# The mask of the context scores: added by VectorE in PSUM instead of by TensorE

## The chip, the core and the metric

The kernel runs on one core of a Trainium2 chip. The metric is the device time of one execution in microseconds (us), as the median of several runs. TensorE is called PE here, VectorE DVE, ScalarE ACT and GpSimd POOL, as in the profile; SP issues most of the DMAs.

## What is computed

One decoder layer over x of shape (2, 1024, 256): gated linear attention, a cross attention over selected context rows, and a causal attention with a mixture of experts, each with a residual and a layer norm. The change touches the cross attention alone. Cut to that part, the reference is

```
q = (x_q @ W_q.T).reshape(b, nq, H, HD)                  # H = 16 heads, HD = 16
c_kv = x_kv @ W_kv_down.T                                # x_kv: 64 context rows per batch
c_sel = c_kv[arange(b)[:, None, None], indices]          # 64 indices per query, of 64 rows
kv = (c_sel @ W_kv_up.T).reshape(b, nq, K, 2, H, HD)
scores = einsum('bqhd,bqkhd->bqkh', q, k) * SCALE
attn = softmax(scores, axis=2)
out = einsum('bqkh,bqkhd->bqhd', attn, v).reshape(b, nq, d)
x = layernorm(x + out @ W_out.T)
```

Each query picks 64 of only 64 context rows, with repeats. The kernel therefore doesn't gather. It counts how often a query picks each row, takes the logarithm of the count (a very negative number where the count is zero), and adds it to that query's scores against all 64 rows. This logarithm is "the mask" below; it is the tile L, one row of 64 values for each query and the same for all 16 heads.

## The kernel before

The 2048 tokens are four blocks of 512, and a block is four tiles of 128 tokens. `cross_blocks` holds the stage, between 182 us and 315 us of the span. Its engines each run an order written out by hand, tied by semaphores: S1, S2, S3 are counted up by PE, V1 to V4 by DVE, A1 to A3 by ACT.

For one tile, `scores(m, t)` on PE makes the scores of 16 heads against 64 context rows, 1024 values per token, in two PSUM banks: twelve matmuls of 256 columns (L1177, high and low parts of both operands), then two matmuls of 512 columns of the identity against Lr, a copy of L in the matmul's type (L1182). Tiles 0 and 2 use banks 0 and 1, tiles 1 and 3 banks 2 and 3. `maximum(m, t)` on DVE (L1374) takes the largest score of each head and writes it, negated, into the tile aug beside the mask. When all four tiles are there, `turn_aug` (L1188) transposes aug on PE, ACT and DVE split it into high and low parts (L1299, L1378), and `exps` (L1203, L1207) computes the scores once more in transposed form, this time with mask and maximum added by a matmul with augT. `exps` doesn't use the scores in PSUM; those serve the maximum alone. Then come the exponentials on ACT (L1303), `values` (L1220, L1226) on PE, `divide` on DVE (L1381, L1384, L1387) and the output projection `wout` (L122).

The loop over m works on two blocks at a time. PE's order in step m is: exps(m, 0), the queries of m + 1, values(m, 0), exps(m, 1), scores(m+1, 0), scores(m+1, 1), values(m, 1), scores(m+1, 2), scores(m+1, 3), the first half of wout(m), turn_aug(m+1), the second half of wout(m), the transposes of X for m + 2. DVE's order is: q_parts(m+1), divide(m, 0), maximum(m+1, 0), maximum(m+1, 1), divide(m, 1), maximum(m+1, 2), maximum(m+1, 3), the normed rows of m - 1 (in step 0 a part of the weights instead), augTlo(m+1), x_parts(m+2), residual(m). In step m = 2 DVE has a few operations of the next stage in between: f_stats ahead of divide(2, 0), and f_scale ahead of maximum(3, 2). The scores of block 0 are made ahead of the loop, between parts of the stage before.

Four waits matter here. scores(m, 2) and scores(m, 3) wait for the maximum of the tile whose banks they take over. maximum waits for S1 of its tile. The first half of wout waits for divide(m, 1). turn_aug waits for the last of the four maxima.

Of the kernel before, what the change touches and what calls it, by code (L numbers as in the profile page):

```python
# [13 lines left out]
F32R = mybir.dt.float32r  # L14
BF16 = mybir.dt.bfloat16
I32 = mybir.dt.int32
ALU = mybir.AluOpType
ACT = mybir.ActivationFunctionType
AX = mybir.AxisListType

P = 128
B = 2
T = 1024
N = B * T
D = 256
KD = D // P
H = 16
# [6 lines left out]
TB = BLK // P  # L34
NCTX = 64
# [7 lines left out]
HG = P // HD  # L43
# [18 lines left out]
class Kernel:  # L62
# [5 lines left out]
    def sb(self, ctx, name, shape, dt=F32, side=None):  # L68
        return ctx.enter_context(self.nc.sbuf_tensor(name, shape, dt, side=side))
# [967 lines left out]
    def cross_steps(self):  # L1037

        self.c_cnt = self.steps("cc_pe2", ["turn"])
        self.s_kblk = self.sem("cb_klo")  # L1040
        self.VL, self.AL = self.steps("cc_dve2", ["least", "none", "L"]), self.steps("cc_act2", ["ln"])
        self.VC, self.AC = self.steps("cb_const", ["Whi", "Wlo", "ident"]), self.steps("cb_const2", ["Khi", "L"])
        self.S1 = self.steps("cb_pe1", ["turn", "q"] + [f"s{t}" for t in range(TB)] + ["aug"])
        self.S2, self.S3 = self.steps("cb_pe2", [f"e{k}" for k in range(H // 2)]), self.steps("cb_pe3", ["pv0", "pv1", "wo"])
        self.A1 = self.steps("cb_act1", ["xT1", "q1", "augThi"])
        self.A2 = self.steps("cb_act2", [f"p{k}" for k in range(H // 2)])
        self.A3 = self.steps("cb_act3", ["sd"])
        self.V1 = self.steps("cb_dve1", ["xT0", "xTlo0", "xTlo1", "q0", "qlo0", "qlo1", "L"] + [f"m{t}" for t in range(TB)] + ["augTlo"])
        self.V2 = self.steps("cb_dve2", ["rs0", "o0", "rs1", "o1"])
        self.V3 = self.steps("cb_dve3", ["y", "stats", "stats_mv"])  # L1050
        self.V4 = self.steps("cb_dve4", ["rstd", "out"])
        part = lambda n: [self.vparts[:, u, n, :].rearrange("p (k n) -> p k n", k=KD) for u in range(2)]
        self.xT, self.qT0, self.cWq = part(0), part(1), self.Wgp
        self.cK = [x[:, :, :].rearrange("p k n -> p (k n)").rearrange("p (b k h c) -> p b k h c", b=B, k=KD, h=HG) for x in self.XTp]
        self.c_passes = ((0, 0), (1, 0), (0, 1))
# [43 lines left out]
    def cross_blocks(self, c):  # L1099


        nc, PS, X, L, ident = self.nc, self.PS, self.X, self.L, self.ident
        sb = lambda n, s, dt=F32: self.sb(c, n, s, dt)
        parts = lambda name, shape: [sb(name + n, shape, F32R) for n in ("_hi", "_lo")]
        aug = sb("aug", [P, TB, P])
        qT, augT = [self.qT0, parts("qT1", [P, KD, BLK])], [parts(f"augT{p}", [P, BLK]) for p in range(2)]
        K, Lr, identr = self.cK, sb("c_Lr", [P, B, T // P, NCTX], F32R), self.identr_c
        pr = sb("pr", [P, H // 2, BLK])

        rs, oT = (self.Kblk[:, x, :, :, :].rearrange("p k h c -> p k (h c)") for x in range(2))  # L1110
# [13 lines left out]
        s_cnt, VL, AL, VC, AC = self.c_cnt, self.VL, self.AL, self.VC, self.AC  # L1124
        S1, S2, S3, A1, A2, A3, V1, V2, V3, V4 = self.S1, self.S2, self.S3, self.A1, self.A2, self.A3, self.V1, self.V2, self.V3, self.V4
        s_banks = lambda t: PS[:, 2 * (t % 2):2 * (t % 2) + 2, :]
        where = lambda m: (m // 2, m % 2 * TB)
# [3 lines left out]
        with nc.Block() as block:  # L1131
# [25 lines left out]
            def _(e):  # L1157
# [7 lines left out]
                def scores(m, t):  # L1165
                    b, tile0 = where(m)
                    e.wait_ge(V1.sem, V1.at(f"m{t - 2}" if t >= 2 else "qlo1", m))
                    e.wait_ge(A1.sem, A1.at("q1", m))
                    if m and t == 1:
                        e.wait_ge(A2.sem, A2.at(f"p{NP_ - 1}", m - 1))  # L1170
                    bank = [PS[:, 2 * (t % 2) + g, :] for g in range(KD)]

                    for n, (u, v) in enumerate(PASSES):
                        for g in range(KD):
                            for r in range(2):
                                R, heads = slice(64 * r, 64 * r + 64), slice(4 * r, 4 * r + 4)
                                e.matmul(bank[r][:, g * 4 * NCTX:(g + 1) * 4 * NCTX], qT[m % 2][u][R, g, t * P:(t + 1) * P],  # L1177
                                         K[v][R, b, g, heads, :].rearrange("p h c -> p (h c)"), start=n == 0 and g == 0, stop=False, skip_group_check=True)
                    if m == 0 and t == 0:
                        e.wait_ge(AC.sem, AC.at("L"))  # L1180
                    for g in range(KD):
                        last = e.matmul(bank[g], identr[:, :], Lr[:, b, tile0 + t, :].unsqueeze(1).broadcast_to((P, HG, NCTX)),  # L1182
                                        start=False, stop=True, skip_group_check=True)
                    last.then_inc(S1.sem, 1)
                def turn_aug(m):
                    e.wait_ge(V1.sem, V1.at(f"m{TB - 1}", m))
# [51 lines left out]
                for t in range(TB):  # L1238
                    scores(0, t)
# [24 lines left out]
                m = NB - 1  # L1264
# [22 lines left out]
            @block.scalar  # L1287
            def _(e):
                e.sem_inc(A2.sem, 1)
                e.sem_inc(A3.sem, 1)  # L1290
                e.sem_inc(self.FA.sem, 1)
                e.sem_inc(self.FD.sem, 1)
                def xT1(m):
                    self.c_x1(e, m)
                def q1(m):
                    self.c_q1(e, m, qT[m % 2][0], 0)
                def augThi(m):
                    e.wait_ge(S1.sem, S1.at("aug", m))
                    e.activation(augT[m % 2][0][:, :], PS[:, 2, :], ACT.Copy).then_inc(A1.sem, 1)  # L1299
                def exps(m, ks):  # L1300
                    for k in ks:
                        e.wait_ge(S2.sem, S2.at(f"e{k}", m))
                        e.activation(pr[:, k, :], PS[:, EB[k % 4], :], ACT.Exp).then_inc(A2.sem, 1)  # L1303
                def deviation(m):
                    self.norm_sd(e, A3, V3, m, mv[m % 2], sd[m % 2])
                for m in range(2, NB):
                    e.sem_inc(self.OA[m].sem, 1)
                self.out_square(e, 2)
                e.wait_ge(VL.sem, VL.at("L"))
                e.activation(Lr[:, :, :, :], L[:, :, :, :], ACT.Copy).then_inc(AC.sem, 1)  # L1310
                self.out_root(e, 2)
                self.out_square(e, 3)
                self.out_copy(e, 2, G3)
                self.out_root(e, 3)
                self.out_copy(e, 3, G3)
                augThi(0)
                self.out_deviation(e, 2)
                xT1(1)
                self.out_rows(e, 2, G2)
                self.out_deviation(e, 3)  # L1320
                for m in range(NB - 1):
                    exps(m, range(4))
                    q1(m + 1)
                    exps(m, range(4, NP_))
                    if m:
                        deviation(m - 1)
                    if m == 2:
                        self.f_deviation(e, 0)
                        self.f_normed(e, 0)
                    if m == 0:  # L1330
                        self.f_weights_hi(e)
                    augThi(m + 1)
                    if m + 2 < NB:
                        xT1(m + 2)
                m = NB - 1
                exps(m, range(4))
                self.f_half(e, 0, 0, (0, 1))
                self.f_half(e, 0, 1, (0, 1))
                exps(m, range(4, NP_))
                deviation(m - 1)  # L1340
                self.f_deviation(e, 1)
                self.f_hi(e, 0, 0, (2, 3))
                self.f_normed(e, 1)
                self.f_hi(e, 0, 1, (0, 1))
                self.f_values_copy(e, 0, (2, 3))
                self.f_half(e, 1, 0, (4, 5))
                self.f_half(e, 1, 1, (4, 5))
                self.f_deviation(e, 2)
                self.f_normed(e, 2)
                self.f_hi(e, 1, 0, (2, 3))  # L1350
                deviation(m)
                self.f_hi(e, 1, 1, (0, 1))
                self.f_deviation(e, 3)
                self.f_values_copy(e, 1, (2, 3))
                self.f_half(e, 2, 0, (4, 5))
                self.f_half(e, 2, 1, (4, 5))
            @block.vector
            def _(e):
# [10 lines left out]
                def q_parts(m):  # L1369
                    self.c_q_parts(e, m, *qT[m % 2], 0)  # L1370
                    mask(m)
                def maximum(m, t):
                    e.wait_ge(S1.sem, S1.at(f"s{t}", m))
                    e.tensor_reduce(aug[:, t, NCTX:NCTX + H], s_banks(t).rearrange("p b (h c) -> p (b h) c", c=NCTX),  # L1374
                                    AX.X, ALU.max, negate=True).then_inc(V1.sem, 1)
                def augTlo(m):
# [65 lines left out]
                m = NB - 1  # L1442
# [1448 lines left out]
```

## Time and profile before

| what | us |
|---|---|
| median of three runs | 1339.21 |
| the three runs | 1335.25, 1339.21, 1340.29 |
| the profiled execution, its own time | 1337.06 |
| its span | 1335.3 |
| PE busy | 1253.5 (94%) |
| DVE busy | 935.5 (70%) |
| ACT busy | 634.7 (48%) |

The span is the time between the first and the last instruction; the execution's own time is 1.8 us more. The profile page gives busy time and share per engine for the whole span. Since the stages differ, this document reads stretches: the windows view gives each engine's busy time in a stretch that one names, and its columns are the stretch, its length, the busy time of PE, PE's weight loads, DVE, ACT and POOL with their instructions in brackets, the granted clock of PE (1.00 is 2.4 GHz, 0.50 is 1.2 GHz), the DMA engines' busy share and GB/s; the timeline lists instructions in order of time, neighbours of a kind merged (x2, x12), with the idle time ahead and who ended it in brackets; the waits view sums those brackets. "DVE aug<-PS" is a DVE instruction that reads PSUM and writes aug.

### The profile page before, as it was taken

What the parts mean: (1) busy time and instruction counts of PE and PEld (TensorE: products, weight loads), DVE (VectorE), ACT (ScalarE), POOL (GpSimd) and SP (SyncE); (2) the same over time, 40 slices, a digit from 0 to 9 for tenths busy, and PEclk for the clock granted to TensorE, in tenths of its full rate; (3) what the DMA queues carried; (4) which work ended last, traced back from release to release, by engine and by line L of the source; (5) the groups of instructions that cost most, each with busy time, mean ns of one, the idle gap of its engine ahead of it and who ended that gap; (6) DMA issues with size and microseconds to landing.
All of it is one profiled execution on the core that took longest, in us unless ns stands there. A gap on an engine that the chain in (4) does not pass through costs nothing.

```text
span 1335.3 us, 19380 instructions
## 1 busy us (share of the span) xinstructions
PE 1253.5 (94%) x7674; PEld 936.4 (70%) x7674; DVE 935.5 (70%) x1437; ACT 634.7 (48%) x954; POOL 251.8 (19%) x275
## 2 busy tenths in 40 slices
PE   8676779998999999999999999999999999999997
PEld 6333557677655555568878888888888888888886
DVE  6998967876998999667677565555556556465657
ACT  6798534464477888863343333323323233233233
POOL 5779830005133333110000000000000000000000
PEclk9888899998999999999999999999999999999999
DMA  8665000015512122121000121101102011010001
GB/s 224 153 132 119 20 18 20 1 64 169 143 51 60 50 68 83 33 65 47 17 16 2 32 72 33 56 15 43 45 13 67 21 33 56 11 47 9 1 17 48
DMA packets 44939, 72.59 MB, mean 54 GB/s; under 512 B 10064, under 2 KB 27136, under 8 KB 44848
## 3 DMA queue, kind: packets, MB, share of 16 engines
q1 hardware_dynamic: 39664, 60.45, 16.5%
q0 software_dynamic: 3648, 10.09, 2.7%
q8 instruction: 61, 1.00, 0.3%
q10 hardware_dynamic: 1536, 0.81, 0.2%
q14 instruction: 30, 0.25, 0.1%
HBM read 43.73 MB, written 10.55 MB: 41 GB/s over the span
## 4 chain that ended last, share of the span: by engine, by line
PE 53%; DVE 2%; ACT 0%; issue 0%; ACTq 0%; DVEq 0%
PE PS L2583 25%; PE PS L2596 25%; PE PS L2346 1%; PE PS L114 0%; PE PS L2609 0%; PE PS L2327 0%; PE PS L2360 0%; DVE OT_all L2744 0%; DVE r_st L2422 0%; DVE r_on L2439 0%; DVE r_on L2419 0%; PE PS L2621 0%; DVE X L2431 0%; DVE x_mid L2735 0%; ACT X L2705 0%
## 5 line engine op out<-in xcount | busy, mean ns | idle before, releaser
L2666 ACT ACTIVATE x_g<-PS,x_bias 128x512 f32<-128x512 f32 x256 | 175.9, 687 | 493.4 <-PE PS L2583 493.3
L2583 PE MATMUL PS<-x_h,x_w 128*128 128x512 f32 x1536 | 398.7, 395 | 0.0
L2596 PE MATMUL PS<-x_mid,x_w 128*128 128x512 f32 x1488 | 383.9, 393 | 1.2 <-DVE x_w L2318 1.2
L2583 PEld LDWEIGHTS PS<-x_h,x_w 128*128 128x128 f32 x1536 | 285.9, 188 | 64.7
L2596 PEld LDWEIGHTS PS<-x_mid,x_w 128*128 128x128 f32 x1488 | 279.6, 188 | 65.6 <-DVE x_w L2318 1.6
L2735 DVE CAST x_mid<-x_g 128x512 fp32r<-128x512 f32 x256 | 109.4, 427 | 266.6 <-ACT x_g L2666 266.2
L2185 DVE TENSOR_REDUCE a_M<-PS 128x2 f32<-128x1024 f32 (+1 forms) x144 | 173.1, 1223 | 25.5 <-PE PS L1882 19.4
L2737 DVE TENSOR_TENSOR x_mid<-x_g,x_mid 128x512 fp32r<-128x512 f32 x256 | 177.2, 692 | 8.8
L2123 ACT ACTIVATE f_parts<-PS 128x512 f32<-128x512 f32 x224 | 120.7, 601 | 35.8 <-PE PS L1936 25.0
L2563 POOL DMA_DIRECT2D x_wb<-route_w x31 | 16.8, 541 | 476.5 <-DVE OT_all L2744 449.9
L234 POOL TENSOR_TENSOR qh<-qh,QT 128x1024 f32<-128x1024 f32 x31 | 73.8, 2397 | 17.7 <-DVE qh L547 17.1
L1959 PE MATMUL PS<-f_parts,aV 128*32 128x256 f32 (+1 forms) x960 | 74.2, 390 | 0.2 <-POOL f_parts L1770 0.2
L547 DVE TENSOR_TENSOR_SCAN qh<-decay,PS 128x1024 f32<-128x1024 f32 x32 | 72.9, 2279 | 1.6 <-ACT decay L671 0.9
L698 ACT ACTIVATE c_hot<-c_idxT,c_cid 128x1024 bf16<-128x1024 bf16 x58 | 63.5, 1137 | 8.8 <-PE PS L368 4.4
L1770 POOL TENSOR_SCALAR_AFFINE_SELECT f_parts<-f_parts 128x512 f32<-128x512 f32 x45 | 28.6, 635 | 162.9 <-ACT f_parts L2123 143.4
L1936 PE MATMUL PS<-aQ,aK 64*128 64x512 f32 x192 | 50.9, 485 | 0.5 <-ACT f_h L2123 0.5
L1936 PEld LDWEIGHTS PS<-aQ,aK 64*128 64x128 f32 x192 | 20.4, 183 | 37.1 <-ACT f_parts L2123 27.2
L2744 DVE SCALAR_TENSOR_TENSOR OT_all<-PS,x_bias,x_wb 128x512 f32<-128x512 f32 x62 | 46.2, 745 | 0.0
L1878 PE MATMUL PS<-aK,aQ 64*128 64x512 f32 (+3 forms) x256 | 36.8, 330 | 6.5 <-PEq L1131 2.7
L540 DVE TENSOR_TENSOR PS<-vring,PS 128x1024 f32<-128x1024 f32 x32 | 39.3, 1229 | 4.8 <-DMA vring<-vT 1.6
L2318 DVE TENSOR_TENSOR x_w<-x_raw,x_w 128x1024 fp32r<-128x1024 f32 x32 | 39.4, 1232 | 1.5 <-ACT x_w L2313 1.5
L1959 PEld LDWEIGHTS PS<-f_parts,aV 128*32 128x32 f32 x960 | 20.1, 108 | 24.2 <-issue 13.8
(395 smaller groups left out, 1580.4 us busy)
## 6 DMA issues: line engine op xcount, KB each, us to landing
vring<-vT SPq DMA_DIRECT2D x32, 512.0 KB, 4.3
x_raw<-L_ffn_e_w SPq DMA_DIRECT2D x32, 512.0 KB, 3.8
qk_parts<-f_parts SPq DMA_DIRECT2D x16, 512.0 KB, 3.0
x_wb<-route_w POOLq DMA_DIRECT2D x31, 256.0 KB, 3.4
aQ<-qk_parts SPq DMA_DIRECT2D x96, 64.0 KB, 2.5
aK<-qk_parts SPq DMA_DIRECT2D x60, 64.0 KB, 2.7
X<-x SPq DMA_DIRECT2D x4, 512.0 KB, 7.1
aK<-qk_parts SPq DMA_DIRECT2D x36, 48.0 KB, 2.0
```

The lines of the kernel that those rows point to most:

```text
L234: e.tensor_tensor(qh[:, jj % RQ, :], qh[:, jj % RQ, :], QT[:, batch(jj // HD)], ALU.mult).then_inc(s_qh, 1)
L547: e.tensor_tensor_scan(qh[:, jj % RQ, :], decay[:, batch(jj // HD)], wide(0), 0.0, ALU.mult, ALU.add).then_inc(s_h, 1)
L698: e.activation(hot[:, n % RS, :], self.idxT[:, :], ACT.Sign, bias=self.cid[:, c:c + 1], scale=2.0).then_inc(s_sg, 1)
L1936: last = e.matmul(bank, K[q][R, s, tile(TB * h if kind == "k0" else kind)], Q[q][R, s, q0:q0 + BLK], start=True, stop=True)
L1959: last = e.matmul(PS[32 * j:32 * j + 32, 7, dst:dst + w], Vs[m % 2][:, kt, j, :], x, start=k in (0, 3) and half == 0, stop=k in (2, NQD - ...
L2123: e.activation(buf[k][:, j, :], PS[:, 4 + b % 3, :], ACT.Exp).then_inc(A.sem, 1)
L2185: e.tensor_reduce(dst, src, AX.X, ALU.max, negate=True).then_inc(VC.sem, 1)
L2583: last = e.matmul(PS[:, f % 2, :], w1[n % 2][u][:, kt, f * P:(f + 1) * P], self.rows(v, k)[:, kt, :], start=m == 0 and kt == 0, stop=m == ...
L2596: last = e.matmul(PS[:, 2 + 2 * (it % 2) + d, :], w2[n % 2][v][:, f, d * P:(d + 1) * P], mid[u][:, f % RM, :], start=f == 0 and m == 0, st ...
L2666: e.activation(g[s % RG][:, :], PS[:, f % 2, :], ACT.Gelu, bias=b1[:, n, f:f + 1]).then_inc(A.sem, 1)
L2735: e.tensor_copy(mid[0][:, f % RM, :], g[s % RG][:, :]).then_inc(V.sem, 1)
L2737: e.tensor_tensor(mid[1][:, f % RM, :], g[s % RG][:, :], mid[0][:, f % RM, :].bitcast(F32), ALU.subtract).then_inc(V.sem, 1)
```

## The change

The two identity matmuls per tile are gone, and with them the tile c_Lr, ACT's copy of L into it (L1310) and PE's wait for that copy. The last of the twelve score matmuls now ends the group and counts up S1. In `maximum`, DVE adds L, broadcast over the 16 heads, to the 128x1024 scores where they lie in PSUM, waits for its own add through a new semaphore, and then reduces as before. Nothing else is touched.

```
@@ scores(m, t), on PE
-                                e.matmul(bank[r][...], qT[...], K[...], start=n == 0 and g == 0, stop=False, ...)
-                    if m == 0 and t == 0:
-                        e.wait_ge(AC.sem, AC.at("L"))
-                    for g in range(KD):
-                        last = e.matmul(bank[g], identr[:, :], Lr[:, b, tile0 + t, :].unsqueeze(1).broadcast_to((P, HG, NCTX)),
-                                        start=False, stop=True, skip_group_check=True)
+                                last = e.matmul(bank[r][...], qT[...], K[...], start=n == 0 and g == 0,
+                                         stop=n == 2 and g == KD - 1, skip_group_check=True)
                     last.then_inc(S1.sem, 1)
@@ on ACT, between out_square(2) and out_root(2)
-                e.wait_ge(VL.sem, VL.at("L"))
-                e.activation(Lr[:, :, :, :], L[:, :, :, :], ACT.Copy).then_inc(AC.sem, 1)
@@ maximum(m, t), on DVE
+                    b, tile0 = where(m)
+                    x = s_banks(t).rearrange("p b (h c) -> p (b h) c", c=NCTX)
                     e.wait_ge(S1.sem, S1.at(f"s{t}", m))
+                    e.tensor_tensor(x, x, L[:, b, tile0 + t, :].unsqueeze(1).broadcast_to((P, H, NCTX)), ALU.add).then_inc(s_masked, 1)
+                    e.wait_ge(s_masked, TB * m + t + 1)
                     e.tensor_reduce(aug[:, t, NCTX:NCTX + H], ...)
```

How the instructions stand on two engines in step m = 1 of the loop, first before and then now. PE, from scores(2, 3) through the first half of wout (L122) to turn_aug (L1188, now L1184); cb_dve1 and cb_dve2 are V1 and V2:

```order
L1177 MATMUL PS<-XTp,vparts 128x256 [waits cb_act1,cb_dve1]
L1177 MATMUL PS<-XTp,vparts 128x256 x11
L1182 MATMUL PS<-c_Lr,c_idr 128x512 x2
L122 MATMUL PS<-c_WoutT,c_Kblk 128x256 [waits cb_dve2]
L122 MATMUL PS<-c_WoutT,c_Kblk 128x256 x3
L1188 MATMUL PS<-ident,aug 128x128 [waits cb_dve1]
L1188 MATMUL PS<-ident,aug 128x128 x3
```

```order
L1177 MATMUL PS<-XTp,vparts 128x256 [waits cb_act1,cb_dve1]
L1177 MATMUL PS<-XTp,vparts 128x256 x11
L122 MATMUL PS<-c_WoutT,c_Kblk 128x256 [waits cb_dve2]
L122 MATMUL PS<-c_WoutT,c_Kblk 128x256 x3
L1184 MATMUL PS<-ident,aug 128x128 [waits cb_dve1]
L1184 MATMUL PS<-ident,aug 128x128 x3
```

Two matmuls of 512 columns are gone from each of the 16 tiles; the waits and the rest of the order stand as they did.

DVE in the same step, from the two maxima of tiles 0 and 1 through divide(1, 1) (L1381, L1384, L1387; now L1379, L1382, L1385) to those of tiles 2 and 3:

```order
L1374 TENSOR_REDUCE aug<-PS 128x16 [waits cb_pe1] x2
L1381 RECIPROCAL c_rc<-PS 128x128 [waits cb_pe3]
L1384 STREAM_SHUFFLE c_Kblk<-c_rc 128x128 [waits cb_dve2]
L1384 STREAM_SHUFFLE c_Kblk<-c_rc 128x128 x3
L1387 TENSOR_TENSOR c_Kblk<-PS,c_Kblk 128x512 [waits cb_spread]
L1374 TENSOR_REDUCE aug<-PS 128x16 [waits cb_pe1] x2
```

```order
L1370 TENSOR_TENSOR PS<-PS,c_L 128x1024 [waits cb_pe1]
L1372 TENSOR_REDUCE aug<-PS 128x16 [waits cb_masked]
L1370 TENSOR_TENSOR PS<-PS,c_L 128x1024 [waits cb_pe1]
L1372 TENSOR_REDUCE aug<-PS 128x16 [waits cb_masked]
L1379 RECIPROCAL c_rc<-PS 128x128 [waits cb_pe3]
L1382 STREAM_SHUFFLE c_Kblk<-c_rc 128x128 [waits cb_dve2]
L1382 STREAM_SHUFFLE c_Kblk<-c_rc 128x128 x3
L1385 TENSOR_TENSOR c_Kblk<-PS,c_Kblk 128x512 [waits cb_spread]
L1370 TENSOR_TENSOR PS<-PS,c_L 128x1024 [waits cb_pe1]
L1372 TENSOR_REDUCE aug<-PS 128x16 [waits cb_masked]
L1370 TENSOR_TENSOR PS<-PS,c_L 128x1024 [waits cb_pe1]
L1372 TENSOR_REDUCE aug<-PS 128x16 [waits cb_masked]
```

Four adds of 128x1024 have come between, two ahead of divide(1, 1) and two behind it.

## Rows read from the trace of the kernel before

**Rows 1.** Windows, three steps of the loop: time, busy per engine, clock, DMA

```profile
206.49:230.42 23.93, 23.69 (x218) 16.80 (x218) 18.39 (x46) 8.55 (x16) 0.00 (x0) 1.00 0.01 2
230.42:254.20 23.78, 23.61 (x217) 16.78 (x216) 18.90 (x46) 7.51 (x13) 0.00 (x0) 1.00 0.01 2
254.20:277.39 23.19, 22.73 (x209) 15.86 (x209) 20.99 (x58) 12.06 (x20) 0.00 (x0) 1.00 0.00 1
```

**Rows 2.** Waits, 206 to 279 us: engine and line <- releaser: total, times, longest

```profile
DVE aug L1374 <- PE PS L1182: 4.3, 5, 1.8
...
DVE c_rc L1381 <- PE PS L1226: 2.0, 3, 0.7
...
PE PS L1188 <- DVE aug L1374: 0.8, 3, 0.5
```

**Rows 3.** Groups of instructions, 182 to 279 us: busy, mean ns, idle before, releaser

```profile
L1374 DVE TENSOR_REDUCE aug<-PS 128x16 f32<-128x1024 f32 x16 | 19.2, 1219 | 6.1 <-PE PS L1182 6.1
...
L1182 PE MATMUL PS<-c_Lr,c_idr 128*128 128x512 f32 x32 | 12.2, 464 | 0.0
```

**Rows 4.** Timeline, step m = 1: start, length, engine, line, operation, idle before

```profile
241.82 0.73 PE L1182 MATMUL PS<-c_Lr,c_idr 128*128 128x512 f32 x2
...
242.48 0.97 PE L1177 MATMUL PS<-XTp,vparts 64*128 64x256 f32 x12
...
242.59 1.22 DVE L1374 TENSOR_REDUCE aug<-PS 128x16 f32<-128x1024 f32 x1 [1.60 <-PE PS L1182]
...
244.16 1.22 DVE L1374 TENSOR_REDUCE aug<-PS 128x16 f32<-128x1024 f32 x1 [0.34 <-PE PS L1182]
...
246.05 0.96 DVE L1381 RECIPROCAL c_rc<-PS 128x128 f32<-128x128 f32 x1 [0.68 <-PE PS L1226]
...
248.00 0.69 DVE L1387 TENSOR_TENSOR c_Kblk<-PS,c_Kblk 128x512 f32<-128x512 f32 x1
...
248.61 2.35 DVE L1374 TENSOR_REDUCE aug<-PS 128x16 f32<-128x1024 f32 x2
...
251.01 0.66 PE L1188 MATMUL PS<-ident,aug 128*128 128x128 f32 x4 [0.17 <-DVE aug L1374]
...
254.20 0.97 PE L1203 MATMUL PS<-vparts,XTp 32*128 32x512 f32 x12
```

**Rows 5.** Timeline, step m = 2, VectorE's end of the chain and PE

```profile
266.48 1.21 DVE L1374 TENSOR_REDUCE aug<-PS 128x16 f32<-128x1024 f32 x1
...
272.39 0.17 DVE L148 RECIPROCAL f_rstd<-f_sd 128x4 f32<-128x4 f32 x1
...
272.67 2.35 DVE L1374 TENSOR_REDUCE aug<-PS 128x16 f32<-128x1024 f32 x2
...
275.08 0.65 PE L1188 MATMUL PS<-ident,aug 128*128 128x128 f32 x4 [0.46 <-DVE aug L1374]
```

**Rows 6.** Timeline, the scores of block 0, ahead of the loop

```profile
185.18 1.22 DVE L1374 TENSOR_REDUCE aug<-PS 128x16 f32<-128x1024 f32 x1 [1.00 <-PE PS L1182]
...
187.21 1.23 DVE L1374 TENSOR_REDUCE aug<-PS 128x16 f32<-128x1024 f32 x1 [0.81 <-PE PS L1182]
...
196.88 2.35 DVE L1374 TENSOR_REDUCE aug<-PS 128x16 f32<-128x1024 f32 x2
...
199.84 0.60 PE L1188 MATMUL PS<-ident,aug 128*128 128x128 f32 x4
```

**Rows 7.** Page, costliest groups: the nearest operations of VectorE on PSUM

```profile
L2744 DVE SCALAR_TENSOR_TENSOR OT_all<-PS,x_bias,x_wb 128x512 f32<-128x512 f32 x62 | 46.2, 745 | 0.0
...
L540 DVE TENSOR_TENSOR PS<-vring,PS 128x1024 f32<-128x1024 f32 x32 | 39.3, 1229 | 4.8 <-DMA vring<-vT 1.6
```

**Rows 8.** Windows in the scan stage, with PE busy and granted clock

```profile
48.00:52.00 4.00, 2.28 (x24) 0.42 (x16) 3.86 (x3) 4.00 (x5) 3.44 (x1) 1.00 0.69 151
...
104.00:108.00 4.00, 1.42 (x16) 0.51 (x16) 3.86 (x3) 3.97 (x5) 3.92 (x3) 0.95 0.46 99
...
108.00:112.00 4.00, 3.30 (x23) 0.94 (x16) 3.86 (x3) 2.91 (x5) 3.92 (x2) 0.62 0.63 135
```

More of the change, by code:

```diff
@@ L1041, in cross_steps @@
         self.VL, self.AL = self.steps("cc_dve2", ["least", "none", "L"]), self.steps("cc_act2", ["ln"])
-        self.VC, self.AC = self.steps("cb_const", ["Whi", "Wlo", "ident"]), self.steps("cb_const2", ["Khi", "L"])
+        self.VC, self.AC = self.steps("cb_const", ["Whi", "Wlo", "ident"]), self.steps("cb_const2", ["Khi"])
         self.S1 = self.steps("cb_pe1", ["turn", "q"] + [f"s{t}" for t in range(TB)] + ["aug"])
@@ L1106, in cross_blocks @@
         qT, augT = [self.qT0, parts("qT1", [P, KD, BLK])], [parts(f"augT{p}", [P, BLK]) for p in range(2)]
-        K, Lr, identr = self.cK, sb("c_Lr", [P, B, T // P, NCTX], F32R), self.identr_c
+        K, identr, s_masked = self.cK, self.identr_c, self.sem("cb_masked")
         pr = sb("pr", [P, H // 2, BLK])
@@ L1176, in scores @@
                                 R, heads = slice(64 * r, 64 * r + 64), slice(4 * r, 4 * r + 4)
-                                e.matmul(bank[r][:, g * 4 * NCTX:(g + 1) * 4 * NCTX], qT[m % 2][u][R, g, t * P:(t + 1) * P],
-                                         K[v][R, b, g, heads, :].rearrange("p h c -> p (h c)"), start=n == 0 and g == 0, stop=False, skip_group_check=True)
-                    if m == 0 and t == 0:
-                        e.wait_ge(AC.sem, AC.at("L"))
-                    for g in range(KD):
-                        last = e.matmul(bank[g], identr[:, :], Lr[:, b, tile0 + t, :].unsqueeze(1).broadcast_to((P, HG, NCTX)),
-                                        start=False, stop=True, skip_group_check=True)
+                                last = e.matmul(bank[r][:, g * 4 * NCTX:(g + 1) * 4 * NCTX], qT[m % 2][u][R, g, t * P:(t + 1) * P],
+                                         K[v][R, b, g, heads, :].rearrange("p h c -> p (h c)"), start=n == 0 and g == 0,
+                                         stop=n == 2 and g == KD - 1, skip_group_check=True)
                     last.then_inc(S1.sem, 1)
```

## The prediction

> **What bounds the kernel now.** I first read the windows view over the three steps of the loop in which the 16 tiles' masks are mostly applied, 206.49 to 277.39 us. PE is busy for 23.69 of 23.93 us, 23.61 of 23.78 and 22.73 of 23.19; DVE for 18.39, 18.90 and 20.99 [rows 1]. So PE sets the length of a step, and DVE has 5.5, 4.9 and 2.2 us of idle time in it. The change moves work from the full engine to the one with room. But an average over a step doesn't say whether the idle time lies where the new work has to go, so the waits view comes next. In the loop DVE waits 4.3 us for the last identity matmul of a tile and 2.0 us for the values' matmuls, and PE waits 0.8 us, once in each of the three steps, for the last maximum [rows 2]. The last number is the one to see: at turn_aug PE already comes a little ahead of DVE, so DVE's chain of maxima and PE's stream end within half a microsecond of each other. The timeline of step m = 1 then gives that chain piece by piece [rows 4].
>
> **What is taken away.** 32 identity matmuls, busy 464 ns each with their overlap [rows 3]. What a tile saves on PE is read off starts instead: from the first identity matmul at 241.82 to the next tile's first score matmul at 242.48 is 0.66 us [rows 4]. Sixteen tiles make 10.6 us, of which 7.9 in the loop. That is all that there could be to win. ACT's copy into c_Lr, about 1 us, goes too; in block 0 it held up PE, since the wait of the first maximum for PE, 1.00 us, is behind it [rows 6].
>
> **What is added.** 16 adds of 128x1024 in PSUM. The nearest row is an add of the same shape with one operand in PSUM, written to PSUM: 1229 ns in 32 of 32 [rows 7]. The scan's output is a plain tile where L is broadcast 16 times, and that is the only difference. From above I bound the price by the scalar-tensor-tensor that reads PSUM with two further operands: 745 ns for 512, so 1.49 us for 1024 [rows 7]. From below: the reduce, which only reads, takes 1.22 us for the same 1024 [rows 3], so I see no reason for less. I take 1.23. Each reduce now waits for its own add, which in the dependent pairs of this trace costs hardly more than the add itself; I put 1.26 us from the start of an add to the start of its reduce. From a reduce to the next operation I take 1.13 us, since two of them in a row take 2.35 [rows 4]. A tile on DVE thus takes 2.4 us in place of 1.2. The L that is added is there long before; the wait for L stays hidden.
>
> By the Trainium skill, VectorE: DVE Perf Modes, section "Mode 1× (REGULAR) — the baseline", a tensor-tensor of fp32 with a PSUM operand does one result per cycle, which at the page's 0.96 GHz is an estimate of 1.07 us for 1024. The 16 adds would then take 2.5 us less than by the row of 1229 ns; I keep to the row.
>
> **Step m = 1, worked out.** Before: the first reduce starts at 242.59 after a wait of 1.60, the second at 244.16 after 0.34, the divide at 246.05 after 0.68, the last two reduces at 248.61, and PE starts turn_aug at 251.01, 8.42 us after the first reduce [rows 4]. Now: S1 comes 0.66 earlier, so DVE can start its first add at 241.93. Two tiles take 4.8; divide, from the reciprocal at 246.05 to the next reduce at 248.61, takes 2.56 and finds its input ready, as PE has less to do ahead of it; two more tiles take 4.8. That is 12.2 us, and PE can start turn_aug at 254.2 in place of 251.0: **+3.2**. The four adds cost 5.0; the waits of 0.34 and 0.68 and the earlier start by 0.66 hide 1.7, and a tenth comes from rounding. All of PE's own saving of 2.6 us in the step turns into waiting: for the maxima of tiles 0 and 1 ahead of scores 2 and 3, for divide ahead of wout, and some 2.9 us in a piece at turn_aug. What follows turn_aug on PE (second half of wout, transposes, and exps at 254.20 [rows 4]) is as long as before, and DVE's and ACT's work behind it hangs on PE's, so the next step starts later by the full amount and doesn't win it back.
>
> **The other steps.** Step m = 0 has the same order with the same idle times: +3.2. In step m = 2 DVE comes out of f_stats and divide(2, 0) late and starts its first reduce at 266.48 without a wait [rows 5], so the earlier S1 is worth nothing there, and f_scale stands ahead of the last pair (272.39 to 272.67). Two tiles 4.8, divide 2.56, f_scale 0.28, two tiles 4.8 and a tenth: turn_aug at 279.0 in place of 275.08 [rows 5], **+3.9**.
>
> Ahead of the loop, the four adds of block 0 cost 5.0. The first two maxima wait 1.00 and 0.81 us for PE's identity matmuls [rows 6], which hides 1.8. The last two reduces run from 196.88 to 199.23 and PE starts turn_aug at 199.84 without a wait [rows 6], so another 0.6 is hidden: **+2.6**. Together 2.6 + 3.2 + 3.2 + 3.9 = **12.9 us**. Nothing later has room for it: PE is what the stages behind it wait for, and their loads start from this stage's end.
>
> **The clock.** In the 10 us ahead of turn_aug PE would be busy for about 4 us, where it is busy almost all of the time today: 1.0 and 1.0 for two tiles of scores, 2.0 for half of wout. The scan stage shows what thin stretches do. After 104 to 108 us, in which PE was busy 1.42 of 4 us, the clock granted in the next 4 us was 0.62, though 48 to 52 us with 2.28 of 4 kept it at 1.00 [rows 8]. A slice of 4 us at a mean of 0.62 is 3.0 us at 1.2 GHz. If such a stretch falls on the full work that follows turn_aug, it costs half its length, 1.5 us; if it falls on the waits, nothing. With about 0.6 such hits per step, three steps give **+2.8**. The sum, from the profiled execution's 1337.1: 1337.1 + 12.9 + 2.8 = 1352.8. The median of the runs lies 2.1 above that execution, so the forecast is **1354.8**.
>
> **Rivals.** (a) The clock stays at 1.00 in the loop. For it: each wait is short, and matmuls lie between them. Against: the row of 1.42 of 4 us. Time: 1339.2 + 12.9 = 1352.1. By the Trainium skill, TensorE: Matmul & The Clock Gate, section "HAM oscillation — how this bites in real kernels", waits that return in every step of a loop can throttle the clock again each time; that speaks for the forecast and against this rival.
>
> (b) The add is dearer, or the clock costs in every step. At 1.49 us an add, 16 × 0.26 = 4.2 more than (a), 1356.3; with a clock loss of 1.5 in each of three steps alone 1356.6; with both 1361. For it: DVE reads and writes PSUM while PE writes the other banks. Against: the add in the scan did that too, at 1229 ns.
>
> (c) DVE catches up. Its other work in a step could move into idle time elsewhere; the floor is its busy time. 18.39, 18.90 and 20.99 plus 4.9 each are 23.3, 23.8 and 25.9 against steps of 23.93, 23.78 and 23.19 [rows 1], so at best the longer of the two engines' needs gives +0.0 to +2.7 a step, about 2 us in all, and 1341 to 1346 with block 0. Against it: DVE's order is written out, and what stands behind the maxima waits for PE.
>
> (d) Not slower: PE sets the end and the adds are hidden. In the loop 12 adds of 1.26 cost 15.1 and 10.3 of it shows, so 0.4 us a tile is hidden. Below an add of 0.4 us the change would gain, as an add of 0.2 us would give 1336. No row of DVE with 1024 elements is near that. That the identity matmuls would not really go is excluded, as the order of PE shows.
>
> **How the numbers follow.** Chances: forecast 0.45 (1353 to 1357), (a) 0.27 (1349 to 1353), (b) 0.16 (1356 to 1361), (c) 0.08, (d) 0.04. The range 1348 to 1361 takes in the first three. 0.5% is 6.7 us, about what a measurement of this kernel can tell from no change: slower by more than that are the first three and part of (c), 0.92; within it 0.06; faster 0.02.
>
> **What would show it.** In the changed profile: the add at 1.23 us, 16 times; PE's wait for the last maximum at turn_aug near 3 us in each step, where it was 0.1 to 0.5; steps of about 27 us (27.1, 27.0, 27.1) plus the clock's part; DVE without idle time from its first add to turn_aug; turn_aug of block 0 later by 2.6; the stages behind the loop unchanged in length. A granted clock below 1.00 between 200 and 290 us would bear out the clock's term, 1.00 throughout rival (a). The forecast is wrong if the adds are much shorter than 1.2 us, if DVE idles between them, or if the next stage starts less late than 11 us.

## The result and the profile after

| | before | changed |
|---|---|---|
| median, us | 1337.82 (4 runs, 1335.25 to 1340.29) | 1352.47 (4 runs, 1351.49 to 1353.49) |
| span of the profiled execution | 1335.3 | 1349.7 |

The changed kernel takes 1.0103 times as long (95% interval 1.0089 to 1.0116), 14.7 us more. The forecast was 1354.8, or 15.6 us above the median that it started from.

The windows view of the changed kernel, over the same three steps of the loop as [rows 1], each from its first matmul of exps(m, 0) to the next step's:

```profile
209.00:237.66 28.66, 22.91 (x209) 16.75 (x208) 23.22 (x50) 8.55 (x16) 0.00 (x0) 0.94 0.01 1
237.66:264.65 26.99, 22.98 (x210) 16.64 (x209) 23.64 (x50) 7.51 (x13) 0.00 (x0) 0.94 0.00 1
264.65:291.80 27.15, 22.02 (x202) 15.74 (x202) 25.73 (x62) 12.06 (x20) 0.00 (x0) 0.94 0.01 1
```

The steps were 23.93, 23.78 and 23.19 us long. PE, which was busy in all but 0.2 to 0.5 us of each, now idles for 4 to 6 us. DVE has 4.7 to 4.8 us more to do. The clock column is new too: 0.94 where it was 1.00.

The waits view, 205 to 292 us, answers to [rows 2]:

```profile
PE PS L1184 <- DVE aug L1372: 5.6, 3, 2.8
PE PS L122 <- DVE c_Kblk L1385: 4.7, 3, 1.6
PE PS L1177 <- DVE aug L1372: 4.4, 4, 1.4
...
DVE PS L1370 <- PE PS L1177: 2.0, 2, 1.1
```

PE's waits for DVE in the loop have gone from 0.8 to 14.7 us, at three places: turn_aug (L1184), the first half of wout (L122) and the scores of tile 3, once also of tile 2 (L1177). Within its chain, DVE waits for PE only ahead of the first add, and in two steps of three. The add itself, from the view of groups, answers to [rows 3, 7]:

```profile
L1372 DVE TENSOR_REDUCE aug<-PS 128x16 f32<-128x1024 f32 x16 | 19.6, 1225 | 0.6
L1370 DVE TENSOR_TENSOR PS<-PS,c_L 128x1024 f32<-128x1024 f32 x16 | 19.6, 1224 | 2.0 <-PE PS L1177 2.0
```

And step m = 1 in the timeline, which answers to [rows 4]:

```profile
249.18 1.23 DVE L1370 TENSOR_TENSOR PS<-PS,c_L 128x1024 f32<-128x1024 f32 x1 [0.95 <-PE PS L1177]
250.44 1.22 DVE L1372 TENSOR_REDUCE aug<-PS 128x16 f32<-128x1024 f32 x1
251.59 1.22 DVE L1370 TENSOR_TENSOR PS<-PS,c_L 128x1024 f32<-128x1024 f32 x1
252.84 1.23 DVE L1372 TENSOR_REDUCE aug<-PS 128x16 f32<-128x1024 f32 x1
253.98 0.95 DVE L1379 RECIPROCAL c_rc<-PS 128x128 f32<-128x128 f32 x1
...
256.53 1.22 DVE L1370 TENSOR_TENSOR PS<-PS,c_L 128x1024 f32<-128x1024 f32 x1
...
260.18 1.22 DVE L1372 TENSOR_REDUCE aug<-PS 128x16 f32<-128x1024 f32 x1
```

```profile
254.12 0.98 PE L1177 MATMUL PS<-XTp,vparts 64*128 64x256 f32 x12 [1.28 <-DVE aug L1372]
256.66 3.63 PE L122 MATMUL PS<-c_WoutT,c_Kblk 128*128 128x256 f32 x8 [1.56 <-DVE c_Kblk L1385]
261.46 0.65 PE L1184 MATMUL PS<-ident,aug 128*128 128x128 f32 x4 [1.17 <-DVE aug L1372]
```

From the first add at 249.18 DVE has no gap until the last reduce, and PE starts turn_aug at 261.46, 12.28 us later. Each of PE's three starts shown follows one of DVE's ends. The half of wout at 256.66 takes 3.63 us, where the half behind turn_aug takes 1.89: the clock is at 1.2 GHz there, which here only eats into the wait.

From the starts of exps(m, 0) and of the first copy of the mask (182.13 us before, 180.90 now), the whole difference of the spans comes out:

| stretch | before | changed | difference |
|---|---|---|---|
| start to the first copy of the mask | 182.13 | 180.90 | -1.2 |
| ahead of the loop, to exps(0, 0) | 24.36 | 28.10 | +3.7 |
| step 0 | 23.93 | 28.66 | +4.7 |
| step 1 | 23.78 | 26.99 | +3.2 |
| step 2 | 23.19 | 27.15 | +4.0 |
| behind the loop | 1057.9 | 1057.9 | 0.0 |
| sum | 1335.3 | 1349.7 | +14.4 |

The first line belongs to a stage that the change doesn't touch; it ranges from 180.3 to 183.3 us over the traces of this study, whatever the kernel. Step 0 and the stretch ahead of the loop hold more than the chain. Step 0 has its turn_aug and the second half of wout at half speed:

```profile
232.94 1.12 PE L1184 MATMUL PS<-ident,aug 128*128 128x128 f32 x4 [2.80 <-DVE aug L1372]
233.85 3.01 PE L122 MATMUL PS<-c_WoutT,c_Kblk 128*128 128x256 f32 x8
```

1.12 and 3.01 us, against 0.65 and 1.89 in step 1. And ahead of the loop, in the windows view, first the kernel before, then the changed one:

```profile
182.13:206.49 24.36, 21.75 (x132) 17.43 (x133) 17.84 (x27) 8.41 (x14) 10.41 (x15) 0.93 0.19 48
```

```profile
180.90:209.00 28.10, 23.11 (x125) 19.61 (x126) 22.54 (x31) 7.50 (x13) 10.40 (x15) 0.70 0.18 43
```

A mean clock of 0.70 over 28.1 us is 16.9 us at 1.2 GHz; 0.93 over 24.4 is 3.4. PE's own stream came last here, not DVE's chain: DVE's last reduce of block 0 starts at 200.76 and takes 1.22 us, and PE comes to turn_aug 0.36 us after its end, with no idle time ahead:

```profile
202.34 0.60 PE L1184 MATMUL PS<-ident,aug 128*128 128x128 f32 x4
```

### The profile page after: what moved, and what is told of

Read it like the earlier page. It is cut to its first block, busy times and chain, and to the rows that moved or that the text cites. A ratio compares the mean times of both kernels' runs of the same rounds, so it can differ in the third digit from the quotient of the medians.

```text
span 1349.7 us, 19331 instructions
## 1 busy us (share of the span) xinstructions
PE 1252.6 (93%) x7642; PEld 939.0 (70%) x7642; DVE 955.0 (71%) x1453; ACT 633.7 (47%) x953; POOL 250.9 (19%) x275
## 4 chain that ended last, share of the span: by engine, by line
PE 52%; DVE 2%; ACT 0%; issue 0%; ACTq 0%; DVEq 0%
PE PS L2581 25%; PE PS L2594 25%; PE PS L2344 1%; PE PS L114 0%; PE PS L2607 0%; PE PS L2325 0%; PE PS L2358 0%; DVE OT_all L2742 0%; DVE r_st L2420 0%; DVE r_on L2437 0%; DVE r_on L2417 0%; PE PS L2619 0%; DVE X L2429 0%; DVE x_mid L2733 0%; ACT X L2703 0%
```

## The experiments

The theory to be tested: in the loop, DVE's chain from S1 of tile 0 to the maximum of tile 3 sets when PE starts turn_aug, and so the length of a step; what PE saves turns into waiting; and the clock adds a little where it falls on PE's full work. The first rival is that PE's stream sets the end, as its 94% of busy time suggests.

The changed kernel and the two with filler were run a second time, side by side. The times are medians of their rounds; the ratio is to the kernel before, run beside them.

### The add taken away: the maximum without the mask

On top of the changed kernel:

```
-                    e.tensor_tensor(x, x, L[:, b, tile0 + t, :].unsqueeze(1).broadcast_to((P, H, NCTX)), ALU.add).then_inc(s_masked, 1)
-                    e.wait_ge(s_masked, TB * m + t + 1)
```

> The identity matmuls are gone as in the changed kernel, and the add on VectorE is gone too: the mask is left out of the maximum. The maximum is only a shift that the softmax divides out again, and the exponentials still get their mask through augT, so that the kernel computes the same softmax. Theory (VectorE's chain of maxima sets turn_aug): PE's saving of 0.66 us a tile counts only as far as the chain shortens, that is by the earlier S1 and the waits of 0.34 and 0.68 us: about 1.3 us in each of the first two steps, 1.0 in the third, 1.1 ahead of the loop, so 4.8 us less than the kernel before, about 1333. Rival (PE's stream sets the end): all 10.6 us come out, about 1327.

Measured: 1332.53 us, ratio 0.9953 (0.9941 to 0.9966). The steps take 22.61, 22.53 and 22.08 us, so 1.3, 1.3 and 1.1 us less than before, as the chain said; PE's removed work would have given 2.6 in each:

```profile
207.57:230.18 22.61, 21.06 (x211) 15.46 (x210) 18.30 (x46) 8.55 (x16) 0.00 (x0) 1.00 0.00 1
230.18:252.71 22.53, 21.12 (x209) 15.50 (x208) 18.81 (x46) 7.51 (x13) 0.00 (x0) 1.00 0.01 2
252.71:274.79 22.08, 20.21 (x202) 14.60 (x202) 20.80 (x58) 12.07 (x20) 0.00 (x0) 1.00 0.01 1
```

PE now waits in every step for DVE's divide and its maximum:

```profile
PE PS L122 <- DVE c_Kblk L1383: 3.5, 3, 1.2
...
PE PS L1184 <- DVE aug L1370: 1.1, 3, 0.6
```

The rival is out in the loop. One part missed: ahead of the loop it took 25.02 us, where 23.3 was worked out from DVE's chain. The mean clock there was 0.80, and PE starts turn_aug of block 0 with no idle time ahead of it, so there the rival holds: PE's stream comes last.

```profile
200.91 0.60 PE L1184 MATMUL PS<-ident,aug 128*128 128x128 f32 x4
```

This is also the version that beats both kernels, by 0.5% against the kernel before: the maximum needs no mask for these inputs.

### Half the add

```
-                    e.tensor_tensor(x, x, L[...].broadcast_to((P, H, NCTX)), ALU.add).then_inc(s_masked, 1)
+                    e.tensor_tensor(x[:, 0:H // 2, :], x[:, 0:H // 2, :], L[...].broadcast_to((P, H // 2, NCTX)), ALU.add).then_inc(s_masked, 1)
```

> The changed kernel with the add over 8 of the 16 heads only, one instruction of 128x512 per tile (the other heads' maximum is then without mask, which only shifts them). Theory (chain): the add costs 0.69 instead of 1.22 us, so turn_aug comes 1.0, 1.0 and 1.7 us later than before in the three steps and 0.5 ahead of the loop: 4.2 us more than the kernel before, with a little for the clock about 1342. Rival (what costs is the extra instruction and its wait, not its length): near the changed kernel, 1350 or more.

Measured: 1343.32 us, ratio 1.0039 (1.0026 to 1.0053). The add takes 691 ns and the steps 24.95, 24.84 and 24.99 us:

```profile
L1370 DVE TENSOR_TENSOR PS<-PS,c_L 128x512 f32<-128x512 f32 x16 | 11.1, 691 | 2.0 <-PE PS L1177 2.0
```

Against step 1 of the changed kernel that is 26.99 - 24.84 = 2.15 us for four adds, 0.54 each, and the add is 0.53 us shorter. So between 691 and 1224 ns all of the add's length shows, and the rival, that the extra instruction and its wait are what costs, is out.

### A quarter of the add, near the break-even

```
+                    e.tensor_tensor(x[:, 0:H // 4, :], x[:, 0:H // 4, :], L[...].broadcast_to((P, H // 4, NCTX)), ALU.add).then_inc(s_masked, 1)
```

> The changed kernel with the add over 4 of the 16 heads, 128x256 per tile, which should take about 0.42 us (the rest of the maximum is then without mask, which only shifts it). The prediction said that an add below 0.4 us would break even. Theory: steps of 23.9, 23.8 and 23.9 us, where the kernel before takes 23.93, 23.78 and 23.19: equal in the first two, 0.7 above in the third, with up to 1 us more ahead of the loop for the clock, so 1339 to 1340. Rival (the break-even lies elsewhere, as the unmasked maximum and the half add don't lie on a line with it): under 1336 or over 1342.

Measured: 1338.61 us, ratio 0.9998 (0.9985 to 1.0012). The add takes 424 ns, and the steps, from the windows view, are

```profile
206.49:230.41 23.92, 21.07 (x209) 15.45 (x209) 19.93 (x50) 8.55 (x16) 0.00 (x0) 1.00 0.00 1
230.41:254.28 23.87, 21.15 (x210) 15.49 (x210) 20.44 (x50) 7.51 (x13) 0.00 (x0) 1.00 0.01 2
254.28:278.22 23.94, 20.50 (x202) 14.69 (x202) 22.53 (x62) 12.06 (x20) 0.00 (x0) 1.00 0.01 1
```

Equal to before in the first two (23.93, 23.78, within 0.1) and 0.75 above in the third (23.19). That the totals are equal is in part chance: in the traces this kernel spends 1.5 us more than the kernel before from the first copy of the mask to the end of step 2 (0.7 of it ahead of the loop) and 1.2 less behind the loop (1056.7 and 1057.9 us). This kernel has PE busy for 21 us where the kernel before has 23.6, in steps of the same length: 2.6 us of PE's work in a step are worth as much as 0.4 us of each of DVE's four maxima.

### The add alone, with the matmuls kept

On top of the kernel before, the identity matmuls stay and `maximum` gets the add:

```
                     e.wait_ge(S1.sem, S1.at(f"s{t}", m))
+                    e.tensor_tensor(x, x, L[:, b, tile0 + t, :].unsqueeze(1).broadcast_to((P, H, NCTX)), ALU.add).then_inc(s_masked, 1)
+                    e.wait_ge(s_masked, TB * m + t + 1)
```

> The kernel before, identity matmuls and all, with the add on VectorE besides (the mask then stands twice in the maximum, which only shifts it). Theory (chain): S1 comes 0.66 us later than in the changed kernel and nothing else; turn_aug 3.8, 3.8 and 3.9 us later than before, 3.5 ahead of the loop, so 15.0 us and some 2.5 for the clock: 1355 to 1356, only 2 to 3 us above the changed kernel though PE does 10.6 us more. Rival (PE's saving was won in the changed kernel and paid back elsewhere): 10.6 us above the changed kernel, 1363.

Measured: 1355.82 us, ratio 1.0129 (1.0115 to 1.0142). Steps:

```profile
212.24:240.03 27.79, 24.00 (x218) 16.72 (x218) 23.13 (x50) 8.55 (x16) 0.00 (x0) 1.00 0.00 1
240.03:269.35 29.32, 25.61 (x218) 18.00 (x217) 23.64 (x50) 7.51 (x13) 0.00 (x0) 0.94 0.01 1
269.35:296.50 27.15, 23.06 (x209) 15.78 (x208) 25.73 (x62) 12.06 (x20) 0.00 (x0) 1.00 0.00 1
```

Step 0 is 3.9 us above before, step 2, where DVE comes late anyway and S1's time doesn't matter, takes 27.15 us as in the changed kernel, to the hundredth. Step 1 has a stretch of low clock on top. So 10.6 us of matmuls more make 3.4 us more than the changed kernel's median, of which the chain explains 1.3 in the loop, 0.65 in each of the first two steps. Ahead of the loop it gave another 0.9; the traces have 28.94 us against 28.10 there, with the clock low in parts of both. The rest of the medians isn't taken apart. Of the 4.3 us between the two spans, 2.4 lie ahead of the first copy of the mask (183.30 and 180.90 us), where the kernels are the same. The rival's 1363 is out.

### Filler where PE waits in the loop

On top of the changed kernel, matmuls of the identity into a bank that nobody reads:

```
+                def filler(n):
+                    for _ in range(n):
+                        e.matmul(PS[:, 4, :]..., identr[:, :], identr[...].broadcast_to((P, TB, P)), start=True, stop=True)
                     scores(m + 1, 2)
+                    filler(4)
                     scores(m + 1, 3)
+                    filler(5)
                     wout(m, range(TB // 2))
+                    filler(10)
                     turn_aug(m + 1)
```

> The changed kernel with matmuls that nobody reads put where PE waits in the loop: 4 of 512 columns ahead of scores(m+1, 3), 5 ahead of the first half of wout and 10 ahead of turn_aug, 0.9, 1.1 and 2.2 us in waits of 1.3, 1.6 and 2.8. Theory (part of the loss is PE's clock at half speed behind the waits): the granted clock stays 1.00 from 210 to 290 us, the steps take 27.1, 27.0 and 27.1 us, and the time is 1 to 2 us under the changed kernel, about 1351. Rival (the clock costs nothing there or the filler delays what follows): the same 1352.5 or more.

Measured: 1349.98 us, ratio 1.0084 (1.0070 to 1.0098). Steps of 27.14, 27.01 and 27.15 us. Since the changed kernel's ratio of 1.0103 is from other rounds, all three were then run side by side, with the next experiment.

### Filler ahead of the loop too

On top of the last:

```
                 scores(0, 0)
                 scores(0, 1)
+                filler(3)
                 scores(0, 2)
+                filler(1)
                 scores(0, 3)
+                filler(3)
                 self.out_turn(e, 2, G3)
+                filler(2)
```

> The kernel with filler matmuls in the loop, and now also where PE waits ahead of the loop: 3 ahead of scores(0, 2), 1 ahead of scores(0, 3), 3 ahead of the transposes of block 2, 2 behind them. In the changed kernel PE's clock was at half speed for 17.1 us there, and the stretch from DVE's first copy of the mask to exps(0, 0) took 28.1 us where the chain alone gives 27.0. Theory (the excess is the clock): that stretch falls to about 27.0, the time by about 1 us against the filler in the loop alone, 1349. Rival (the excess is DVE's chain, which I mis-added): it stays at 28.1 and the time at 1350.

Measured: 1350.37 us, ratio 1.0082 (1.0061 to 1.0103). The stretch ahead of the loop did fall, to 26.97 us:

```profile
181.78:208.75 26.97, 21.86 (x133) 17.79 (x133) 22.44 (x31) 7.73 (x13) 10.42 (x15) 0.94 0.20 45
```

That is 2.6 above before, the figure that the chain gave, and PE now waits for DVE's last maximum of block 0, so with the clock up the chain comes last here:

```profile
202.14 0.63 PE L1184 MATMUL PS<-ident,aug 128*128 128x128 f32 x4 [1.91 <-DVE aug L1384]
```

The median didn't follow.

### The three side by side

> The changed kernel itself once more, so that it and the two with filler stand side by side in the same rounds. Expected 1352.5. Theory (clock stretches fall at different places from one execution to the next and cost 1.5 us where they meet full work): its three steps sum to 81.3 us where no stretch meets work, with 0 to 3 times 1.5 us on top.

> Filler in the loop, once more. Theory: the three steps take 81.3 us together at a granted clock of 1.00, and the median is 1 to 3 us under the changed kernel in the same rounds. Rival (the 2.5 us seen before came from the different sets of rounds): no difference.

> Filler in the loop and ahead of it, once more. Theory: the stretch ahead of the loop takes 27.0 us in place of 28.1 and the median is 1 us under the filler in the loop alone. Rival (what is won ahead of the loop is lost in the spread of the scan stage, or given back): no difference between the two in the same rounds.

Measured in the same rounds, with the kernel before at 1336.04: the changed kernel 1354.83 (ratio 1.0142, 1.0123 to 1.0160), with filler in the loop 1350.47 (1.0107, 1.0088 to 1.0125), with filler ahead of it too 1351.15 (1.0113, 1.0095 to 1.0130). The steps, changed kernel first:

```profile
209.35:238.04 28.69, 22.98 (x211) 16.81 (x210) 23.22 (x50) 8.55 (x16) 0.00 (x0) 0.94 0.00 1
238.04:265.02 26.98, 22.97 (x210) 16.63 (x209) 23.64 (x50) 7.51 (x13) 0.00 (x0) 0.94 0.00 1
265.02:292.14 27.12, 21.96 (x201) 15.73 (x201) 25.73 (x62) 12.06 (x20) 0.00 (x0) 0.94 0.00 1
```

```profile
209.11:236.24 27.13, 26.17 (x230) 18.97 (x229) 23.13 (x50) 8.55 (x16) 0.00 (x0) 1.00 0.00 1
236.24:263.21 26.97, 26.11 (x228) 18.97 (x227) 23.65 (x50) 7.51 (x13) 0.00 (x0) 1.00 0.01 2
263.21:290.37 27.16, 25.39 (x220) 18.09 (x220) 25.73 (x62) 12.06 (x20) 0.00 (x0) 1.00 0.00 1
```

The changed kernel alone thus came out at 1.0103 in one set of rounds and at 1.0142 in the other, 14.7 and 18.8 us above the kernel before, and the two intervals don't meet. So an interval covers the spread within a set of rounds and not that between sets, and a difference of a few us between kernels of different rounds says little.

With 3 us more of useless matmuls in each step PE keeps its clock and step 0 loses its 1.5 us; steps 1 and 2 don't change, as their low stretches lay on waits. The medians differ by 4.4 us, more than those 1.5, and the two intervals still touch. In the two profiled executions another 1.9 us lie behind the loop (1060.9 and 1059.0 us). There, between 575 and 620 us, the clock fell in both, and didn't in the kernel before. First the kernel before, then the changed one of these rounds; since the latter runs some 15 us later, the window holds partly other work, but the kernel before kept 1.00 from 560 us on as well:

```profile
575.00:620.00 45.00, 42.62 (x247) 33.78 (x244) 33.65 (x66) 21.62 (x34) 3.60 (x6) 1.00 0.26 83
```

```profile
575.00:620.00 45.00, 42.84 (x267) 28.85 (x268) 26.69 (x59) 27.21 (x45) 4.25 (x7) 0.89 0.18 57
```

This fall, between 586 and 602 us, is in all six traces of kernels that have the full add and not the two mask matmuls, with filler or without, and in none of the other six. Behind the loop those six took 1057.9 to 1060.9 us, the others 1056.3 to 1057.9. So the 0.0 in the table above, from one pair of traces, may understate by 1 to 2 us what the changed kernel loses there; why the clock falls at that place isn't shown. How much of the 4.4 us is the filler's is open. As for filler ahead of the loop, it showed nothing in the medians in either set of rounds. In the second trace the clock fell at another place of the same stretch, behind the start of turn_aug (mean 0.88 over 28.60 us), so the filler there doesn't keep the clock up reliably.

### The unmasked maximum with filler ahead of the loop

```
                 scores(0, 3)
+                filler(4)
                 self.out_turn(e, 2, G3)
+                filler(2)
```

> The kernel with the unmasked maximum and no identity matmuls, plus filler ahead of the loop where its PE waited 2.0 and 1.1 us: 4 ahead of the transposes of block 2, 2 behind them. It too had its clock low there, for 6.8 us from 189.6, and took 25.0 us to exps(0, 0) where I had worked out 23.3. Theory (the clock took the difference): 23.5 us, and about 1.5 us less than without filler, 1331. Rival: 25.0 and 1332.5 again.

Measured: 1333.01 us, ratio 0.9954 (0.9937 to 0.9970). In the trace the stretch fell from 25.02 to 22.44 us, with the clock at 0.92 instead of 0.80, 1.1 below the 23.5 expected. That figure came from DVE's chain, but PE again starts turn_aug of block 0 with no idle time ahead, so PE's stream sets the end of this stretch and more of its saved matmuls counts there:

```profile
198.40 0.60 PE L1184 MATMUL PS<-ident,aug 128*128 128x128 f32 x4
```

The median is that of the kernel without filler. So a higher clock goes with the shorter stretch in these two traces, and a gain in the median isn't shown. The unmasked maximum without filler remains the version to keep.

## The prediction step by step: why it came out, and the step that failed

**What bounds.** Right. That PE is busy and DVE has room is true of the kernel before, and the row that mattered was PE's small wait at turn_aug. The kernel with the unmasked maximum and the one with the quarter add show both sides of it: in the loop PE's saving is worth only as much as DVE's chain lets through.

**The add's price.** Taken as 1.23 us from the scan's add, measured 1.224. The estimate of 1.07 from the Trainium skill, VectorE: DVE Perf Modes, section "Mode 1× (REGULAR) — the baseline", was 0.16 too low for 1024 elements (and by it the 16 adds would take 2.6 us less than by the row, not 2.5); the adds of 512 and 256 took 691 and 424 ns, so twice the columns cost 533 ns more from 512 to 1024 and 267 from 256 to 512. That is one element per 1.04 ns, as the page's one result per cycle at 0.96 GHz has it, and 0.16 us on every instruction, which the estimate left out.

**The steps.** With the clock at 1.00 the chain gives 27.1, 27.0 and 27.1 us, and the kernel with filler took 27.14, 27.01 and 27.15. The differences of turn_aug within a step were 3.2, 3.2 and 3.9 in the forecast; measured from the start of exps(m, 0) they are 3.20, 3.21 and 3.95. Ahead of the loop 2.6 was forecast, and 2.6 was measured where the clock held. Together that is 13.0, against 12.9 forecast. Two smaller statements came out otherwise. ACT's copy of L hardly held up PE in block 0: in the trace of the kernel before, a weight load waits 0.27 us for it and no matmul does. And PE's wait at turn_aug, put near 3 us in every step, was 2.8, 1.2 and 1.7, since in steps 1 and 2 the half of wout ahead of it ran at half speed and used the time up.

**The clock: the step that failed.** The prediction put +2.8 us on it, as 0.6 hits of 1.5 us in each of the three steps (which is 2.7), and nothing ahead of the loop. In the profiled execution the clock fell once in each step, three times and not 1.8, but only once on full work, in step 0 for 1.5 us; the other two falls lay on waits and cost nothing. The place it had left out, ahead of the loop, cost 1.1 us (28.10 against 26.97). So the 2.6 us are one full hit in the loop and 1.1 us in a place that was put at nothing, and that the sum is near 2.8 is luck. Rival (a), a clock of 1.00, has the lengths of steps 1 and 2 right, though the clock wasn't 1.00 in them, and the measured 1352.47 lies in its range of 1349 to 1353 and not in the forecast's 1353 to 1357: the number alone doesn't tell the two apart, the clock column does. By the Trainium skill, TensorE: Matmul & The Clock Gate, section "HAM oscillation — how this bites in real kernels", waits that return in a loop can slow the clock each time. The trace agrees: 0.94 in each step, and 1.00 when the waits are filled. The section's example waits 3 to 5 us for a DMA in every turn; here the waits are for DVE, and the longest was 2.8 us.

**The start value.** The forecast added 2.1 us between a profiled execution and the median. In the changed kernel the median lay 1.0 above its profiled execution, so 1.1 of the forecast's 2.3 us too many are that. The other 1.2 are the stretch ahead of the first copy of the mask, which was that much shorter in the changed kernel's trace and which the change doesn't touch.

**The rivals.** (b), a dearer add, fell with 1224 ns. (c), DVE catching up, fell with the steps of 27 us and the stretch behind the loop, 1057.9 us in both. (d) gave a break-even of 0.4 us per add; the quarter add of 424 ns took 0.8 us more over the three steps and came out at a ratio of 0.9998.

## What to carry to other kernels

Work moved from a full engine to one with room is free only where the room lies: add it to the receiving engine's chain between two hand-overs, not to its busy share, and ask how much of the giver's saving is already waiting. Four adds of 1.2 us stood on the path here, and 2.6 us of saved matmuls in each step became waits. And before asking which engine should do an operation, ask whether the result needs it: a maximum that only shifts a softmax needs no mask, as long as the masked entries don't lie so far above the others that the exponentials vanish. That limit is argued; no run here tests it.

## What the runs showed of the hardware

- The clock falls behind stretches in which PE is thinly used, not only behind idle ones: in the changed kernel it fell while PE had worked for 1.31 of the last 3 us (254 to 257 us), and the granted clock was 0.50 in the next 3:

```profile
254.00:257.00 3.00, 1.31 (x13) 1.11 (x14) 2.92 (x12) 0.00 (x0) 0.00 (x0) 0.93 0.00 0
257.00:260.00 3.00, 3.00 (x8) 2.19 (x7) 2.96 (x3) 0.00 (x0) 0.00 (x0) 0.50 0.00 0
```

- A change early in a kernel can go with such falls in stages that it doesn't touch: between 575 and 620 us the clock was at 1.00 before and at 0.96 and 0.89 in two executions of the changed kernel. The stretch behind the loop, the same code in all twelve traces, ranged from 1056.3 to 1060.9 us, which is as much as some of the effects that one looks for.
- A dependent pair on DVE cost about 0.1 us: from an add to its own reduce, over a semaphore, it is 1.26 us from start to start, and from the reduce to the next operation, which doesn't read it, 1.14 to 1.15, with 1.22 to 1.23 for either instruction.
